# Attention mask added by sixteen 32x32-tile matmuls directly ahead of the scores, with four shifted masks

## The diff under test

The mask of a head's bank is no longer one matmul of the full array but four matmuls of 32 rows by 32 columns, so 16 for the four heads. They stand in one function, all directly ahead of the scores, four heads for each strip of 32 output partitions; they wait for all four heads' exponentials of the former group. Each head reads its mask from other partitions, so three copies of the adjacency matrix, shifted by 32, 64 and 96 rows, are loaded into the memory of the state at the start, and GpSimd makes three more masks of them. `turn_states(g + 4, q)`, which stood behind the scores in TensorE's order, now stands ahead of the masks. The two raw bias rows move into the state's memory too, and VectorE's first write of the state waits for both uses.

```diff
--- before.py
+++ after.py
@@ -139,7 +139,9 @@
 
         ident = sb(ctx, "ident", [P, P])
         ident_bf = sb(ctx, "ident_bf", [P, P], BF16)
-        mask = sb(ctx, "mask", [P, 1, P], BF16)
+
+
+        mask = sb(ctx, "mask", [P, HEADS, P], BF16)
         wqkv = sb(ctx, "wqkv", [P, 3 * DIM])
         xr = [sb(ctx, f"xr{q}", [P, GB, DIM]) for q in range(2)]
         state = sb(ctx, "state", [P, STEPS, BATCH])
@@ -199,7 +201,10 @@
 
 
         w_raw = sb(gcn_mem, "w_raw", [P, 2 * MAX_SKIP - 1, 4, P])
-        b_raw = sb(gcn_mem, "b_raw", [4 * MAX_SKIP, 2, P])
+
+        SHIFTED = (HEADS - 1) * P // BATCH
+        adj_shifted = state[:, 0:SHIFTED, :].rearrange("k t b -> k (t b)").rearrange("k (h j) -> k h j", j=P)
+        b_raw = state[0:4 * MAX_SKIP, SHIFTED:SHIFTED + 4, :].rearrange("k t b -> k (t b)").rearrange("k (n j) -> k n j", n=2)
         b_sum = sb(gcn_mem, "b_sum", [4 * MAX_SKIP, P])
         ax = [sb(gcn_mem, f"ax{q}", [P, GB * STEPS]) for q in range(2)]
         pre0 = [sb(gcn_mem, f"pre0{q}", [P, GB, DIM]) for q in range(2)]
@@ -242,7 +247,7 @@
 
 
         half_made, var1_done, var2_done = sem("half_made"), sem("var1_done"), sem("var2_done")
-        adj_in, wg0_in, wg1_in, bg0_in, bg1_in = (sem(s) for s in ("adj_in", "wg0_in", "wg1_in", "bg0_in", "bg1_in"))
+        adj_in, shifted_in, wg0_in, wg1_in, bg0_in, bg1_in = (sem(s) for s in ("adj_in", "shifted_in", "wg0_in", "wg1_in", "bg0_in", "bg1_in"))
         w_in = [sem(f"w_in{n}") for n in range(2 * MAX_SKIP - 1)]
         lstm_biases_in, qkv_weights_in = sem("lstm_biases_in"), sem("qkv_weights_in")
         x_in = [sem(f"x_in{q}") for q in range(2)]
@@ -381,6 +386,10 @@
 
             load_weights(0)
             sp.dma_start(bg1_rows[:], bg1.partition_broadcast(P)).then_inc(bg1_in, 16)
+            for h in range(1, HEADS):
+                shift = h * HEAD_DIM
+                sp.dma_start(adj_shifted[shift:P, h - 1, :], adj[0:P - shift]).then_inc(shifted_in, 16)
+                sp.dma_start(adj_shifted[0:shift, h - 1, :], adj[P - shift:P]).then_inc(shifted_in, 16)
             for g in range(2, GROUPS):
                 load_x(g, g % 2)
                 if g <= QUADS:
@@ -425,7 +434,8 @@
             pool.memset(minus_half[:], -0.5).then_inc(half_made, 1)
             pool.memset(eps[:], EPS).then_inc(half_made, 1)
             pool.wait_ge(half_made, 2)
-
+            pool.wait_ge(shifted_in, 16 * 2 * (HEADS - 1))
+            pool.tensor_scalar(mask[:, 1:HEADS, :], adj_shifted, 0.0, MASKED, ALU.is_equal, ALU.mult).then_inc(mask_made, 1)
 
             def pass1_hi(g, q):
                 if not exists(g):
@@ -720,18 +730,22 @@
                                    start=True, stop=True)
                 mm.then_inc(v_mm, 1)
 
-            def masks(g, h):
+            def masks(g):
                 if not exists(g):
                     return
                 if g == 0:
 
-                    pe.wait_ge(gate_done, ALL_GATES - HEADS + 1 + gates_of(1).index(S_BANK[h] - 4))
-                    pe.wait_ge(mask_made, 1)
+                    pe.wait_ge(gate_done, ALL_GATES)
+                    pe.wait_ge(mask_made, 2)
                     pe.wait_ge(ident_bf_made, 1)
                 else:
-                    pe.wait_ge(exp_done, (g - 1) * HEADS + h + 1)
-                pe.matmul(bank[:, S_BANK[h], :].rearrange("i (b j) -> i b j", b=GB), ident_bf[:],
-                          mask[:].to_broadcast([P, GB, P]), start=True, stop=False)
+                    pe.wait_ge(exp_done, g * HEADS)
+                for c in range(HEADS):
+
+                    for h in range(HEADS):
+                        rows = head((h + c) % HEADS)
+                        pe.matmul(bank[head(c), S_BANK[h], :].rearrange("i (b j) -> i b j", b=GB), ident_bf[rows, rows],
+                                  mask[rows, h:h + 1, :].to_broadcast([HEAD_DIM, GB, P]), start=True, stop=False)
 
             def scores(g, q):
                 if not exists(g):
@@ -799,8 +813,7 @@
                     turn_states(3, 1)
 
             lstm_schedule(pe, job, between)
-            for h in range(HEADS):
-                masks(0, h)
+            masks(0)
             scores(0, 0)
 
             def body(g, q):
@@ -808,18 +821,15 @@
                 turn_outputs(g - 2, q)
                 piece_k(g + 1, r)
                 piece_v(g + 1, r)
-                masks(g + 1, 0)
                 piece_q(g + 1, r)
                 turn_probs(g, 0)
                 values(g - 1, r)
                 turn_probs(g, 1)
-                masks(g + 1, 1)
                 turn_x1(g + 2, q)
                 turn_probs(g, 2)
-                masks(g + 1, 2)
-                masks(g + 1, 3)
+                turn_states(g + 4, q)
+                masks(g + 1)
                 scores(g + 1, r)
-                turn_states(g + 4, q)
                 turn_probs(g, 3)
 
             attention_schedule(body)
@@ -1043,6 +1053,10 @@
             def pass1_hidden(g, q):
                 if not exists(g):
                     return
+                if isinstance(g, int) and g == 0:
+
+                    dve.wait_ge(mask_made, 2)
+                    dve.wait_ge(bias_sum, 1)
                 dve.wait_ge(tanh1_done, g + 1)
                 dve.wait_ge(gate1_done, g * 3 + 3)
                 dve.tensor_tensor(group_states(state, g), gate1[q][2][:].rearrange("k (b t) -> k b t", b=GB),
```

## The computation

```python
def layer1(h, W, adj):                       # h: 64 x 128 x 128
    q, k, v = split_heads(h @ W)             # four heads of 32
    mask = jnp.where(adj == 0, -jnp.inf, 0.0)
    scores = jnp.einsum('bhid,bhjd->bhij', q, k) / np.sqrt(32) + mask
    attn = jax.nn.softmax(scores, axis=-1)
    return merge_heads(jnp.einsum('bhij,bhjd->bhid', attn, v))

x = _layernorm(x + layer0(x, adj, ...))
x = _layernorm(x + layer1(x, W, adj))
```

## The kernel as it stood

| what | before |
|---|---|
| median of 3 runs | 500.38 us (499.72 to 501.98) |
| the profiled execution, its own time | 499.39 us |
| its span in the trace | 497.5 us |
| mean granted TensorE clock | 0.978 |
| PE busy | 461.6 us (93%) |
| ACT busy | 369.8 us (74%) |
| DVE busy | 365.1 us (73%) |
| POOL busy | 226.6 us (46%) |

### One profiled run, no edit

One profiled execution on the slowest core, in us unless ns is written; L12 is line 12 of the kernel. 1 busy time (PEld: TensorE's weight loads), 2 busy tenths in 40 slices (PEclk: granted clock), 3 DMA queues, 4 the chain that ended last, 5 costly groups with the idle time before them and its releaser, 6 DMA issues.

```text
span 497.5 us, 9497 instructions
## 1 busy us (share of the span) xinstructions
PE 461.6 (93%) x3268; PEld 371.8 (75%) x3268; DVE 365.1 (73%) x779; ACT 369.8 (74%) x998; POOL 226.6 (46%) x250
## 2 busy tenths in 40 slices
PE   5999999989999999999999997968999999999952
PEld 4889998867778899998888886746677766666641
DVE  1677788877677787877655684586898889888545
ACT  2698888877768667576656752389999999999980
POOL 0033334453446334252522324313488878867671
PEclk9999999999999999999999997999999999999995
DMA  4422120100000000000000000000011211210102
GB/s 133 127 85 61 43 63 21 42 0 1 1 2 0 1 1 1 0 0 2 0 1 0 1 21 21 22 22 22 24 43 51 81 45 43 76 34 23 41 26 65
DMA packets 30011, 15.52 MB, mean 31 GB/s; under 512 B 1008, under 2 KB 29968, under 8 KB 29968
## 3 DMA queue, kind: packets, MB, share of 16 engines
q1 hardware_dynamic: 29616, 14.81, 10.6%
q10 hardware_dynamic: 352, 0.15, 0.1%
HBM read 10.76 MB, written 4.19 MB: 30 GB/s over the span
## 4 chain that ended last, share of the span: by engine, by line
PE 72%; ACT 11%; DVE 9%; issue 3%; POOL 3%; DMA 1%; POOLq 0%; ACTq 0%; SPq 0%; DVEq 0%
PE bank L541 14%; PE bank L542 14%; PE bank L543 14%; ACT probs L946 7%; PE bank L758 4%; PE bank L744 3%; PE bank L552 3%; PE bank L574 3%; PE bank L771 3%; PE bank L700 3%; PE bank L562 3%; PE bank L719 2%; PE bank L708 2%; PE bank L733 2%; PE bank L678 1%
## 5 line engine op out<-in xcount | busy, mean ns | idle before, releaser
L912 ACT ACTIVATE gate<-bank,gate_bias 128x512 f32<-128x512 f32 (+1 forms) x182 | 112.8, 666 | 12.9 <-PE bank L543 11.8
L946 ACT ACTIVATE probs<-bank,neg_max 128x128 f32<-128x128 f32 x256 | 91.6, 384 | 7.6 <-DVE neg_max L1103 7.1
L915 ACT ACTIVATE cell_tanh<-cell 128x512 f32<-128x512 f32 (+1 forms) x50 | 30.6, 613 | 68.3 <-DVE cell L1086 61.9
L541 PE MATMUL bank<-state_hi,wih_lo 128*128 128x512 f32 (+1 forms) x182 | 72.0, 396 | 0.0
L542 PE MATMUL bank<-state_lo,wih_hi 128*128 128x512 f32 (+1 forms) x182 | 71.6, 393 | 0.0
L543 PE MATMUL bank<-state_hi,wih_hi 128*128 128x512 f32 (+1 forms) x182 | 71.6, 393 | 0.0
L455 POOL TENSOR_TENSOR cell<-gate,cell 128x512 f32<-128x512 f32 (+1 forms) x32 | 43.0, 1342 | 61.4 <-ACT gate L912 61.2
L946 ACT ACTIVATION_READ_ACCUMULATOR probs<-bank,neg_max 128x1 f32 x256 | 56.8, 222 | 0.0
L541 PE MATMUL bank<-hid_hi,whh_lo 128*128 128x512 f32 (+1 forms) x128 | 49.2, 384 | 0.2 <-DVE hid_lo L1097 0.2
L542 PE MATMUL bank<-hid_lo,whh_hi 128*128 128x512 f32 (+1 forms) x128 | 49.1, 384 | 0.0
L543 PE MATMUL bank<-hid_hi,whh_hi 128*128 128x512 f32 (+1 forms) x128 | 48.8, 381 | 0.0
(11 more groups left out here) (115 smaller groups left out, 1060.0 us busy)
## 6 DMA issues: line engine op xcount, KB each, us to landing
xr<-in_x SPq DMA_DIRECT2D x32, 256.0 KB, 2.9
out_dram<-res SPq DMA_DIRECT2D x16, 256.0 KB, 2.4
w_raw<-in_L_gnn_Wih SPq DMA_DIRECT2D x4, 256.0 KB, 3.3
w_raw<-in_L_gnn_Whh SPq DMA_DIRECT2D x3, 256.0 KB, 3.5
wqkv<-in_L_gnn_W SPq DMA_DIRECT2D x1, 192.0 KB, 3.3
wg<-in_L_gnn_Wg ACTq DMA_DIRECT2D x2, 64.0 KB, 2.7
bg_rows<-in_L_gnn_bg SPq DMA_DIRECT2D x2, 64.0 KB, 4.7
adj_nat<-in_adj SPq DMA_DIRECT2D x1, 64.0 KB, 2.2
```

The lines of the kernel that those rows point to most:

```text
L541: pe.matmul(out_bank, lo, x_hi, start=first, stop=False)
L912: act.activation(columns(gate[j.turn][k], p), columns(bank[:, j.banks + k, :], p), GATE_FUNCTION[k], bias=gate_bias[:, 4 * (p - 1) + k:4 * ...
L915: act.activation(columns(cell_tanh[j.turn], p), columns(cell[j.side], p), ACT.Tanh).then_inc(tanh_done, 1)
L946: e = act.activation(probs[h][:, b, :], bank[:, S_BANK[h], batch(b)], ACT.Exp, bias=neg_max[:, h, b:b + 1], accum_out=den[q][:, b * HEADS ...
```

## Timing with the edit

Run time went up by 2.8%.

The changed kernel takes 514.22 us, the median of four runs (513.2 to 516.39), against 500.12 us for the kernel before beside it: the ratio is 1.0275, with a 95% interval of 1.0241 to 1.0308. It is about 14 us slower.

A forecast was written before the change was run, and what follows sets the result against it. The prediction took the attention loop, closed by ScalarE's 0.40 us idle stretch, to bound the kernel. Moved transposes, 11.3 us, and tiled masks, 3.5 us, summed to 14.8 us: 515.2 us, between 510.5 and 521.5.

The forecast's parts named there:

- What bounds the bodies: Attention bodies: ScalarE's one idle stretch, 0.40 us, waiting for the maximum of head 0, closes the loop from body to body.
- The moved transposes: Ahead of the masks: turn_states waits for ScalarE's x1T copy; masks start 0.94 us later in 12 bodies, 11.3 us.
- The sixteen tiles: Between wait and scores: sixteen tiled masks take 0.55 us instead of 0.32, 0.23 us more in 15 bodies, 3.5 us.
- The saved work in the middle of the body: Middle of the body: three masks leaving save TensorE 0.66 us, but it then waits for ScalarE, so nothing is gained.
- The start: Kernel start: the loads and GpSimd's masks lie in idle time.
- The other side: Attention bodies: saved 0.66 us and tiles in about 0.25 us let scores start earlier, about 498 us; chance of faster 0.03.

## Looking back

### Why the prediction was right, and where two of its terms missed

**The main cause.** The kernel is 14 us slower because the transposes of the LSTM states were moved from behind the scores to ahead of the masks. They write the PSUM bank that holds the turned x1 of another group, so they wait for ScalarE's copy of it, and that copy stands behind the last exponential in ScalarE's order. Wait and transposes lie in the loop exponential, mask, scores, maximum, next exponential, which closes with each body: the steady bodies grew from 9.69 to 10.79 us. With the transposes alone put back behind the scores and all else as changed, the kernel took 500.79 us, 0.9995 of the kernel before (0.9976 to 1.0014). With the kernel before changed in nothing but that order, it took 512.41 us, 1.0232 of it.

**What bounds the bodies: right.** The prediction held that ScalarE's 0.40 us idle stretch, ended by the maximum of head 0, closes the loop, so any delay of the scores lengthens the body one for one. The scores' start moved by 1.17 us against the copy of x1T (1.67 instead of 0.50), and ScalarE's idle stretch grew by 1.17, to 1.57 us. The body grew by a little less, 1.10 us, from 9.69 to 10.79, as ScalarE went from its first exponential to the copy of x1T in 7.15 us instead of 7.21; what saved it that is not followed.

**The moved transposes: the mechanism right, the size too small.** The masks were forecast 0.94 us later and came 1.12 us later. The forecast took 0.06 us from the end of the copy to the transposes; they started 0.15 us behind it (copy from 402.77 for 0.60, states at 403.52). It took 0.44 us from the transposes to the masks, and it was 0.55. The forecast's own two terms also add up to 0.92 us, not 0.94, a slip of 0.2 us over 12 bodies. The split into wait and work was tested: with only the wait ahead of the masks the bodies were 10.21 us apart instead of 9.73, so 0.48 us is the wait; the transposes, with their later start (0.15 us behind the copy's end, where the masks alone start 0.06 behind it), bring it to 10.79, another 0.58.

**The sixteen tiles: too dear in the forecast.** The step was that sixteen tiled matmuls need at least about 0.5 us to issue, because the scores issue 32 in 1.17 us; it took 0.55 us from mask to scores, 0.23 more than before. The trace has 0.37 us, so 0.05 us more than the single full mask. That floor was wrong: the scores' rate is not a rate of issue that holds for these. The scores of a group are 16 matmuls in float32, four for each bank, which the trace records as 32; the tiles are bf16 and smaller. Which of these differences counts no run tells. Measured on whole bodies the tiles cost 0.04 us (9.73 against 9.69 us, and 9.58 against 9.54 in the bodies without states), some 0.6 us in 15 bodies, which 500.79 us as a whole can't tell from nothing.

**The two misses cancel in part, and one term was absent.** Forecast were 12 bodies at 0.94 us and 15 at 0.23: 11.3 and 3.5, together 14.8 us. The steady bodies show 1.06 and 0.04, which would make 12.7 and 0.6, together 13.3 us. The profiled executions differ by 13.40 us from the first scores to the last, but not in equal parts: 11.0 in ten steady bodies, 0.39 in the first body, 1.93 in the second and 0.05 in the last three. In the second the scores took 2.09 us instead of 1.17, with a granted clock of 0.86 from 338 to 350 us where the kernel before had 1.00; the forecast had nothing for the clock. It is one execution of each kernel, so how often this happens is not shown. The forecast of 515.2 us lay 1.0 us above the measured 514.22, closer than its terms deserve.

**The saved work in the middle of the body: right that it is worth nothing.** Three full masks, 0.66 us, left the middle of the body. With the transposes behind the scores TensorE waits 0.68 us for the exponentials, where before it waited 0.27, and the time is the same. Another 0.22 us had not been gained in the first place: from the value projection to the first turned probabilities TensorE takes 1.97 us with a mask in between (409.11 to 411.08) and 1.96 without it (401.52 to 403.48).

**The start: right.** The six loads of shifted rows and GpSimd's three masks, and VectorE's wait for them, show in no time that the runs resolve: with them in place and the order restored the kernel took 500.79 us against 501.02. The mask operation, of 1.51 us, stood at 9.94 us, in a stretch in which GpSimd had nothing else to do:

```profile
9.94 1.51 POOL L438 TENSOR_SCALAR mask<-state 128x384 bf16<-128x384 f32 x1 [8.39 <-DMA state<-in_adj]
```

**The other side: it would have needed the copy of x1T ahead of the wait.** The prediction's way to a gain was that the scores could start earlier. They did not: the earliest start of the masks is set by the last exponential, 0.18 us after the copy's start even with the order restored.

**What the tiles themselves are worth.** In the same place, behind the last exponential, four full masks took the kernel to 509.06 us and sixteen tiles to 500.79. So the tiling is worth 8.3 us against a form that nobody had used, and nothing that the runs resolve against full masks spread over the body (501.02 us), of which only the last was on the loop.

### What to carry to other kernels

Before work is moved in an engine's order, list the waits that it brings along: here a step of about 0.5 us brought a wait for a PSUM bank that another engine frees only after the event the loop turns on, and the wait was nearly half of the cost (0.48 of 1.06 us a body). An engine that is 97% busy in a stretch, as TensorE was before (9.69 of 10 us), need not be the one that closes the loop, and 0.66 us less work on it bought nothing: ask which single idle stretch closes the loop, and count what lands between its two ends. Making work cheaper pays only for the part of it that lies there; three of the four full masks did not.

### What the runs showed of the hardware that was not expected

Sixteen tiles of 32x32, each with 512 columns in bf16, took 0.43 us from the first one's start to the last one's end (the profile models the ends of matmuls), at a granted clock of 1.00 (2.4 GHz), where one full mask took 0.38 to 0.39 us, and the scores could start 0.37 us after the first tile. That is (0.43 - 0.38)/15, some 3 ns a tile. The Trainium skill, in "TensorE: Matmul & The Clock Gate", Part 3 on packing small matmuls, states that the span of a pack is the time of one matmul plus about 4 ns for each further tile, also for 16 tiles of rows and columns together; the trace agrees.

From the transposes to the next matmul it was 0.47 us where a full mask followed and 0.55 us where the tiles did. Four full masks at 0.22 us each, 0.88 us, needed 0.96 us until the 32-row scores started. It is 0.08 us more in either case, where the shape changes. The Trainium skill, in "TensorEngine Tiling (Array Packing)", Key Properties, states that a change of the tiling mode drains TensorE; these two steps fit that, and no run here took the switch away by itself: the number of weight loads and the data type change with the shape.
